# Router logits as bfloat16 products of a three-way split, with the remainders made on GpSimd

### Which function is being tuned?

```python
x = x + gnn(layernorm(x), adj, ...)          # three hops, relu

def ffn(x, switch_w, switch_b, expert_w, expert_b):   # x = layernorm(x)
    xf = x.reshape(N, D)                     # N = 16384 rows, D = 256
    logits = xf @ switch_w.T + switch_b      # E = 16 experts
    probs = softmax(logits)
    route_probs, routes = max(probs), argmax(probs)
    pos = (number of earlier rows with the same route)
    keep = pos < capacity                    # int(1.2 * N / E)
    y = expert_w[routes] @ xf + expert_b[routes]
    return where(keep, y, xf) * route_probs
x = x + ffn(layernorm(x), ...)
```

### What does the change do?

The float32 rows `xft` are used as three bfloat16 parts. The first is the upper half of each float32 word, read in place with a stride (`upper`). GpSimd subtracts it from `xft` to make `xfr`, whose upper halves are the second part, and subtracts those from `xfr` to make the third, `xf3`, written as bfloat16; this is `last_part`, once for each graph, and it stands behind `x0` and ahead of the scatters in GpSimd's queue. The switch weights are split once into three bfloat16 parts beside each other, `swp` (`switch_parts`). The logits are six matmuls in the program instead of two, each with 48 columns instead of 16, and they wait for `xf3`. VectorE adds the three column groups with a reduction for four graphs (`lgs`), and the scaling reads that from SBUF instead of PSUM.

```diff
@@ -154,7 +154,12 @@
         ve2 = sb("ve2", [P, 2, G])
         nm2 = sb("nm2", [P, 2, G])
         swc = sb("swc", [P, KT, E])
+        swp = sb("swp", [P, KT, 3, E], BF16)
+        swr = sb("swr", [P, 2, KT, E])
         xft = sb("xft", [P, D])
+        xfr = sb("xfr", [P, D])
+        xf3 = sb("xf3", [P, D], BF16)
+        lgs = sb("lgs", [P, G, E])
         lg = sb("lg", [P, G, E])
         mx = sb("mx", [P, G])
         df = sb("df", [P, G, E])
@@ -321,6 +330,17 @@
         def bat(it, rel):
 
             return it * NB + rel // G
+
+        def upper(v):
+
+            return v.bitcast(BF16).rearrange("p (d h) -> p d h", h=2)[:, :, 1]
+
+        def log_span(b2, j, m=1):
+
+            o = (b2 * G + j) * 3 * E
+            return ps_log[:, o:o + m * 3 * E]
+
+        SWS = slice(2 * G * 3 * E, 2 * G * 3 * E + E)
 
         def xr(i):
 
@@ -524,6 +544,10 @@
                 if it * BODY + k == 0:
                     pool.wait_ge(d_ewn, 16)
                     pool.tensor_scalar(ewn[:], ewn[:], -1.0, None, ALU.mult).then_inc(s_ewn, 1)
+                if it * BODY + k == 2:
+                    switch_parts()
+                if valid(it, k - LAG_XFT):
+                    last_part(it, k - LAG_XFT)
                 rows_first = it * BODY + k >= B - 1
                 i = woven(it, k - 1)
                 if i is not None and not rows_first:
@@ -549,6 +573,24 @@
                     pool.wait_ge(d_ew[e % EPP], 16 * (e // EPP + 1))
                     pool.dma_start(ewr[:, e % EPP], negs[e:e + 1].to_broadcast([P, KT, D]),
                                    accum_op=ALU.add).then_inc(d_ewd[e % EPP], 16)
+
+            def switch_parts():
+
+                pool.wait_ge(s_swc, 1)
+                pool.tensor_copy(swp[:, :, 0, :], swc[:]).then_inc(s_swp, 1)
+                pool.wait_ge(s_swp, 1)
+                pool.tensor_tensor(swr[:, 0], swc[:], swp[:, :, 0, :], ALU.subtract).then_inc(s_swp, 1)
+                pool.wait_ge(s_swp, 2)
+                pool.tensor_copy(swp[:, :, 1, :], swr[:, 0]).then_inc(s_swp, 1)
+                pool.wait_ge(s_swp, 3)
+                pool.tensor_tensor(swp[:, :, 2, :], swr[:, 0], swp[:, :, 1, :], ALU.subtract).then_inc(s_swp, 1)
+
+            def last_part(it, g):
+
+                pool.wait_ge(s_xfe, it * BODY + g + 1)
+                pool.tensor_tensor(xfr[:], xft[:], upper(xft[:]), ALU.subtract).then_inc(s_xfr, 1)
+                pool.wait_ge(s_xfr, it * BODY + g + 1)
+                pool.tensor_tensor(xf3[:], xfr[:], upper(xfr[:]), ALU.subtract).then_inc(s_xf3, 1)
 
             def row_factors(it, g):
                 r = g % BODY
@@ -612,8 +654,10 @@
             pool.wait_ge(s_pc, 10)
             phase_a(pool, slot_fn, -LEAD_X0, 1)
 
+            last_part(IT, BODY - 2)
             for g in range(OUT_LEFT - IT * BODY, G30):
                 row_scatter(IT, g)
+            last_part(IT, BODY - 1)
             tokens(IT, G30)
             pool.wait_ge(s_slot, NG - 1)
             row_scatter(IT, G30)
@@ -1019,16 +1063,18 @@
 
                 dve.wait_ge(s_sws, 1)
                 dve.scalar_tensor_tensor(
-                    swc[:], ps_log[:, 2 * G * E:2 * G * E + E].rearrange("p (o e) -> p o e", o=1)
+                    swc[:], ps_log[:, SWS].rearrange("p (o e) -> p o e", o=1)
                     .to_broadcast([P, KT, E]), -1.0 / D, sw[:], ALU.mult, ALU.add).then_inc(s_swc, 1)
 
             def scaled_logits(it, g):
                 b = bat(it, g)
                 r = g % BODY
                 dve.wait_ge(s_log, b + 1)
+                dve.tensor_reduce(lgs[:], log_span(g // G % 2, 0, G).rearrange("p (g c e) -> p g e c", c=3, e=E),
+                                  AX_X, ALU.add).then_inc(s_lgs, 1)
                 dve.wait_ge(s_r2, b + 1)
-                dve.tensor_tensor(lg[:], per_expert(ps_log[:, g // G % 2 * G * E:(g // G % 2 + 1) * G * E]),
-                                  over_experts(rows[:, r:r + G, RSTD]), ALU.mult).then_inc(s_lgr, 1)
+                dve.wait_ge(s_lgs, b + 1)
+                dve.tensor_tensor(lg[:], lgs[:], over_experts(rows[:, r:r + G, RSTD]), ALU.mult).then_inc(s_lgr, 1)
 
             def add_bias(it, g):
                 b = bat(it, g)
@@ -1445,7 +1491,7 @@
                 if it * BODY + k == 1:
                     pe.wait_ge(d_r, 32)
                     for t in range(KT):
-                        mm = pe.matmul(ps_log[:, 2 * G * E:2 * G * E + E], onesf[:], sw[:, t, :],
+                        mm = pe.matmul(ps_log[:, SWS], onesf[:], sw[:, t, :],
                                        start=(t == 0), stop=(t == KT - 1))
                     mm.then_inc(s_sws, 1)
                 if it * BODY + k == B:
@@ -1465,14 +1511,17 @@
             def logits(it, g):
                 j = g % G
                 b2 = g // G % 2
-                pe.wait_ge(s_xfe, it * BODY + g + 1)
+                pe.wait_ge(s_xf3, it * BODY + g + 1)
                 if it * BODY + g == 0:
-                    pe.wait_ge(s_swc, 1)
+                    pe.wait_ge(s_swp, 4)
                 if j == 0:
                     ge(pe, s_lgr, bat(it, g))
-                for t in range(KT):
-                    mm = pe.matmul(ps_log[:, (b2 * G + j) * E:(b2 * G + j + 1) * E], xft[:, t * P:(t + 1) * P],
-                                   swc[:, t, :], start=(t == 0), stop=(t == KT - 1), skip_group_check=True)
+                parts_of = [upper(xft[:]), upper(xfr[:]), xf3[:]]
+                for n, part in enumerate(parts_of):
+                    for t in range(KT):
+                        mm = pe.matmul(log_span(b2, j), part[:, t * P:(t + 1) * P],
+                                       swp[:, t].rearrange("p c e -> p (c e)"), start=(n == 0 and t == 0),
+                                       stop=(n == 2 and t == KT - 1), skip_group_check=True)
                 if j == G - 1:
                     mm.then_inc(s_log, 1)
 
```

More of the change, by code:

```diff
@@ L270, in graph_then_experts @@
         s_xfe = sem("s_xfe")
+        s_xfr = sem("s_xfr")
+        s_xf3 = sem("s_xf3")
+        s_swp = sem("s_swp")
+        s_lgs = sem("s_lgs")
         s_log = sem("s_log")
```

### Where does the old version spend its time?

One profiled execution on the slowest core, in us unless ns is written; L12 is line 12 of the kernel. 1 busy time (PEld: TensorE's weight loads), 2 busy tenths in 40 slices (PEclk: granted clock), 3 DMA queues, 4 the chain that ended last, 5 costly groups with the idle time before them and its releaser, 6 DMA issues.

```text
span 725.4 us, 17931 instructions
## 1 busy us (share of the span) xinstructions
PE 694.9 (96%) x4714; PEld 616.5 (85%) x4714; DVE 646.1 (89%) x3129; ACT 480.4 (66%) x1509; POOL 455.1 (63%) x540
## 2 busy tenths in 40 slices
PE   8799999999999999999999999999999999997991
PEld 7688888779898989989989998999999999986891
DVE  5699999999999999999999999999999998889881
ACT  3466767666667676666767667676766767666780
POOL 5345666546666666666766666666666666577775
PEclk9999999999999999999999999999999999998997
DMA  9955666434544434334544444434444433245640
GB/s 275 217 133 131 171 167 165 121 122 161 154 154 153 153 127 154 119 123 158 159 149 158 142 140 148 132 115 135 155 147 149 143 104 105 78 128 189 172 145 1
DMA packets 95458, 104.33 MB, mean 144 GB/s; under 512 B 10729, under 2 KB 85622, under 8 KB 95360
## 3 DMA queue, kind: packets, MB, share of 16 engines
q1 hardware_dynamic: 77168, 66.01, 30.4%
q0 software_dynamic: 15312, 34.26, 15.1%
q10 hardware_dynamic: 2880, 2.92, 1.4%
HBM read 54.13 MB, written 54.76 MB: 150 GB/s over the span
## 4 chain that ended last, share of the span: by engine, by line
PE 85%; DVE 5%; SPq 2%; issue 2%; DMA 2%; POOL 1%; ACT 1%; POOLq 0%; DVEq 0%
PE ps_z12a L1359 11%; PE ps_z12b L1359 11%; PE ps_lgb L1359 10%; PE ps_z0a L1359 8%; PE ps_z0b L1359 7%; PE ps_lga L1474 6%; PE ps_z0b L1442 4%; PE ps_z0a L1442 4%; PE ps_z12b L1421 4%; PE ps_xt L1461 4%; PE ps_xt L1389 3%; PE ps_z12a L1421 3%; PE ps_lgb L1505 3%; PE ps_t L1435 2%; PE ps_t L1410 2%
## 5 line engine op out<-in xcount | busy, mean ns | idle before, releaser
L587 POOL DMA_INDIRECT out<-lent,tok x143 | 145.9, 1020 | 126.4 <-DVE lent L1273 102.6
L574 POOL DMA_INDIRECT rowbuf<-rows,idx x128 | 129.8, 1014 | 52.5 <-issue 27.4
L652 ACT CAST xth<-ps_xt 128x256 fp32r<-128x256 f32 x128 | 47.8, 373 | 114.1 <-PE ps_xt L1389 113.8
L522 POOL TENSOR_SCALAR x<-xin,nm,r 128x256 f32<-128x256 f32 x128 | 84.6, 661 | 19.0 <-PE ps_xt L1389 13.1
L726 ACT ACTIVATE x<-rin 128x255 f32<-128x255 f32 x143 | 86.8, 608 | 4.8 <-DMA rin<-rowbuf 4.8
L1474 PEld LDWEIGHTS ps_lga<-swc,xft 128*128 128x128 f32 x512 | 76.7, 190 | 10.9
L707 ACT ACTIVATE od<-rows,oc,oa 128x256 f32<-128x256 f32 x128 | 77.1, 602 | 0.1
L868 DVE TENSOR_TENSOR xtl<-ps_xt,xth 128x256 fp32r<-128x256 f32 x128 | 54.1, 422 | 16.0 <-ACT xft L699 12.0
L1474 PE MATMUL ps_lga<-swc,xft 128*128 128x16 f32 x512 | 65.7, 242 | 0.0
L518 POOL TENSOR_TENSOR r<-ve,mhalf 128x4 f32<-128x4 f32 x31 | 32.5, 1050 | 46.2 <-ACT ve L687 46.2
L998 DVE SCALAR_TENSOR_TENSOR rows<-hb,xin 128x256 f32<-128x256 f32 x128 | 57.0, 445 | 1.5
(11 more groups left out here) (222 smaller groups left out, 2343.7 us busy)
## 6 DMA issues: line engine op xcount, KB each, us to landing
rin<-rowbuf SPq DMA_DIRECT2D x143, 130.0 KB
out<-od SPq DMA_DIRECT2D x32, 512.0 KB, 5.6
xin<-in_x SPq DMA_DIRECT2D x31, 512.0 KB, 4.2
ain<-in_adj SPq DMA_DIRECT2D x32, 256.0 KB, 4.8
ewr<-in_ewT SPq DMA_DIRECT2D x16, 256.0 KB, 4.1
ewr<-negs POOLq DMA_DIRECT2D x16, 256.0 KB, 4.6
out<-lent,tok POOLq DMA_INDIRECT x143, 3.2
rowbuf<-rin ACTq DMA_DIRECT2D x1, 2080.0 KB, 15.4
```

The lines of the kernel that those rows point to most:

```text
L522: pool.tensor_scalar(x0[:, g % 2, :], xin[:, g % BODY, :], nm1[:, q, g % G:g % G + 1], r1[:, q, g % G:g % G + 1], ALU.add, ALU.mult).then_ ...
L574: pool.indirect_dma_start(out=rowbuf, out_offset=bass.IndirectOffsetOnAxis(ap=idx[:, i:i + 1], axis=0), in_=rows[:, r, :], in_offset=None, ...
L587: pool.indirect_dma_start(out=out.rearrange("g n d -> (g n) d"), out_offset=bass.IndirectOffsetOnAxis(ap=tok[:, i % RY:i % RY + 1], axis=0 ...
```

### How fast was the old version?

| what | value |
|---|---|
| median of 3 runs | 727.02 us (726.89 to 727.83) |
| the profiled execution | 727.18 us, span 725.4 us |
| TensorE matmul (PE) | 694.9 us busy, 96% |
| TensorE weight load (PEld) | 616.5 us, 85% |
| VectorE (DVE) | 646.1 us, 89% |
| ScalarE (ACT) | 480.4 us, 66% |
| GpSimd (POOL) | 455.1 us, 63% |
| of it, the normalised rows `x0` (L522) | 128 of them, 661 ns in the mean |
| chain that ended last | PE 85%, DVE 5% |

### What did the forecast say?

TensorE was taken to bound the kernel before, GpSimd after the change: 727 plus 62 (+68 steady steps, -6 first steps, tail hardly changed) is 789, lowered to 783 us for gaps hiding a part; range 750 to 812.

### Did it help?

Run time went up by 7.7%.

The changed kernel takes 785.04 us (median of 8 runs, 781.44 to 785.80), the kernel before 728.32 us beside it: 1.077 times as long, with a 95% interval of 1.075 to 1.079. The profiled execution took 781.88 us with a span of 780.0 us. The first lines of its page are the busy times; the chain that ended last follows.

What follows compares the result with a forecast made beforehand.

Steps and rivals of the forecast that it cites:

- the steady steps: Some 97 graph steps carrying both scatters: each 0.7 us longer as GpSimd needs 5.65 us a graph, +68 us.
- the first steps: First 30 graph steps, lacking the output scatter: GpSimd still fits, a gain of about 0.2 us each, -6 us.
- the tail: End of the kernel, mostly expert tiles: hardly changes.
- gaps ahead of GpSimd's scatters: GpSimd's queue: these gaps should hide a part of the added work, so 783 us is taken instead of 789.
- the forecast path: At the logits: they wait for GpSimd's second subtraction, so TensorE follows GpSimd, at 5.65 us a graph.
- TensorE's gain: Logits matmuls: 0.56 us falls to 0.3 to 0.35, about 28 us over 128 graphs were TensorE still the limit.
- VectorE gets one small reduction in four graphs, which fits: VectorE, once in four graphs: the added reduction fits; no cost was given for it.
- The strongest way to the other side: GpSimd's waits of 4.6 us hold subtractions of about 0.45 us; TensorE stays limit, about 702 us; chance of faster 0.08.

### Why the time was predicted well, and where its terms were wrong

**The cause.** The prediction was that GpSimd, 63% busy before, gets two dependent subtractions of 128x256 a graph, has room for only a part of them, and becomes the limit; 783 us. The kernel took 785.04 us, 56.7 more than the kernel before (728.32). The main cause is that GpSimd's queue is full, and it is shown: without the two subtractions, and with the rest of the change in place, the kernel took 728.03 us, the time of the kernel before. With GpSimd kept at work about as long by powers of one and two columns, which read next to nothing, it took 773.57 us. So 45.5 of the 57 us go with the length of GpSimd's queue. With the subtractions added to the kernel before and read by no product, it took 766.95 us (+38.5), though no logit waited for them; that run has VectorE's delay in it too, which is told below. That the total fits so well is luck in part: its terms missed both ways and cancelled, 68 us for the steady steps against 35.5, -6 for the first steps against +12.6, 0 for the tail against +6.5. A further 6 us were taken off because gaps ahead of GpSimd's scatters should hide a part of the work; these gaps, 0.15 to 0.83 us, stayed.

**The path.** It was said that the logits wait for the second subtraction and that TensorE follows GpSimd there. In the changed kernel TensorE waited 4.5 us at the logits and 37.8 us for `svs`, a small result of VectorE, and in the chain that ended last VectorE has 41% and GpSimd 4%. Only with the powers in place of the subtractions did the forecast path show itself: 51.3 us of waits at the logits, and 47% of the chain for GpSimd.

**The steady steps.** It was said that a subtraction takes 0.7 to 0.8 us and the wait between the two 0.2, so 1.7 us for the pair, and a step grows from 4.95 to 5.65 us: +68 us. Measured, a subtraction takes 0.61 us (the median of 128 is 613 ns), the second starts 0.08 us after the first has ended, and the pair costs 1.3 us. The starting point was too low as well: the 20.35 us that the prediction counted for four graphs are 5.09 us a graph, and over 96 steps it was 5.07. The way of reckoning the queue was right: 15.8 us of GpSimd work for four graphs and 5.2 more are 21.0 us, and the trace has 21.78, of which 1.05 are waits for ScalarE. The step grew from 5.07 to 5.44 us, which is +35.5 us over 96 steps. The Trainium skill, GPSIMD Engine Reference, Elementwise — side-by-side cycle accounting, has about 2.6 cycles an element at 1.2 GHz for a two-input operation, so as an estimate 555 ns for 256 elements, ahead of its fixed cost. The 613 ns of the trace agree with that.

**The first steps.** A gain of 6 us was forecast for the 30 steps that lack the output scatter, because GpSimd would fit there. They became 12.6 us slower: the first expert tile leaves VectorE at 173.7 us instead of 161.1. The queue is the smaller part of that. The same point comes at 161.8 us with the new products alone (no subtractions, no reduction), at 165.6 with the reduction added, at 168.0 with the powers on GpSimd, and at 173.7 with the subtractions. So 3.8 us go with the reduction, 2.4 with the length of the queue, and 5.7 with subtractions in place of powers, that is, with VectorE held up. The subtractions beside the old logits give 173.3 us, and taking 47.6 us of work off GpSimd in the changed kernel did not help there (175.7). These are readings from one profiled execution of each kernel.

**The tail.** It was said to change hardly; it grew by 6.5 us (84.0 against 77.5). With the powers in place of the subtractions it is 84.1 us, without either 77.9, so it belongs to GpSimd's queue.

**TensorE's gain.** 0.2 to 0.25 us a graph was forecast for the bfloat16 products, as the difference of 0.56 and 0.3 to 0.35 us. They hold TensorE for 0.17 us instead of 0.36: both terms were about 0.2 us too high, and the gain of 0.19 came out near the forecast all the same. What failed is "VectorE gets one small reduction in four graphs, which fits". With the subtractions and the reduction left out the kernel took 711.35 us, with the reduction back 728.03: the reduction and the wait of the scaling for it cost 16.7 us, 0.52 us in each batch, on an engine 89% busy on the average and without slack in just that step. The strongest way to the other side was that cheap subtractions would fit into GpSimd's waits and leave 702 us. It was out of reach: with subtractions that cost nothing the change would have brought nothing.

**What was not foreseen.** The subtractions hold VectorE up. Its addition of the bias to the logits, with two tensors from SBUF, took 676 ns in the mean instead of 247. With GpSimd's powers in place of the subtractions it took 234 ns. VectorE's result `svs` is then late, and TensorE waits 37.8 us for it, where it waited 10.6 us without the subtractions and 2.8 beside the powers. The Trainium skill, SBUF — State Buffer, Who interferes with whom, states that a VectorE instruction with two SBUF inputs contends with a GpSimd instruction that reads SBUF, and that one with at most one does not, outside the 2-port modes. The trace agrees for additions of two tensors and for reductions: the reduction from PSUM took 351 ns beside the subtractions and 350 beside the powers. A scalar operation of 128x4 with one SBUF input did get longer, 351 ns instead of 185 (177 beside the powers), and no run shows in which mode it ran. In time this second cause is worth the 11.5 us between 773.57 and 785.04, or some more, since the powers made GpSimd's queue 0.08 us a graph longer than the subtractions do.

**Two limits close together.** With VectorE's two statistics taken over 16 columns instead of 256, 64 us of work less, the changed kernel took 770.29 us (-14.8). With GpSimd's two powers of four graphs made products, 47.6 us less, it took 769.03 us (-16.0), and VectorE's busy time fell by 16.2 us with it, because the subtractions then met other instructions. Neither engine alone sets the time of the changed kernel. What stays open is what the subtractions would cost through VectorE alone, with a GpSimd queue that has room for them: no run has that.

### What carries over to other kernels?

Before work moves to an engine that looks idle, add up its queue over one full period with its gaps, and set the sum against the waits for other engines in that period: a share of 63% left room for 4.6 us in 20.35, and the work was 5.2. Then ask which instructions of the other engines the new ones will run beside: here that was worth at least 11.5 of the 57 us. Look at the heaviest step, not at the mean, also on an engine that gets "only" a small follow-up: 0.35 us of reduction in one step of four cost 16.7 us. To see whether a gain exists at all, run the change without the moved work; here that run showed 728.03 us and ended the question of a cheaper split.

### What did the runs show of the hardware?

- Held up by GpSimd: two-input VectorE instructions of 128x64 and 128x16 went from 247 to 676 ns and from 148 to 395 ns in the mean when they fell beside GpSimd's 128x256 subtractions, and one ended within 0.1 us of the end of the GpSimd instruction that it met. GpSimd's normalisation of 128x256, with one input tensor, does the same: a two-input VectorE instruction of 128x64 that met it took 0.53 us, where it took 0.21 in the kernel before, and ended 0.09 us after it.
- A GpSimd power of four columns does not hold VectorE up for its length: one ran from 421.67 for 1.05 us, and a two-input VectorE instruction of 128x128 (its median is 292 ns) started beside it at 421.69 and took 0.34 us. Powers of one and two columns left the bias addition at 234 ns.
- Powers are dear on GpSimd: 575 ns for one column, 776 for two and about 1,060 for four in the mean, where a subtraction of 256 columns takes 613 (median).
- Six bfloat16 matmuls of 48 columns with their own weights hold TensorE for 0.17 us, both where all six read their weights with a stride of two elements and where four do; four float32 ones of 16 columns hold it for 0.36.
